# A graph attention layer on one core: the output stores issued by ACT, and SP's loads in a new order

### Which function is being tuned?

```python
h = relu(layernorm(x))                                   # (50000, 128)
hn = (h @ W_node.T).reshape(N, 4, 32); e = (edge_attr @ W_edge.T).reshape(E, 4, 32)
att = sum(concat([hn[src], hn[dst], e], -1) * a, -1)     # (E, 4)
att = where(att > 0, att, 0.2 * att)
m = maximum(segment_max(att, dst), 0); ex = exp(att - m[dst])
denom = segment_sum(ex, dst) + (E - deg)[:, None] * exp(-m)
out = x + segment_sum((ex / denom[dst])[:, :, None] * hn[src], dst)
```

### What does the change do?

The store of the output rows, with its register load and its wait for o, moves from SP's step to the end of ACT's step; ACT also does the first store of the windows and the first two loads of relative rows. SP reads the four edge registers and the node register in one load per step. At the start, the check of the sorted destinations and the last round's starts go from ahead of the first loads to SP's steps 1, 4 and 5; the loads of nodes 0, 1 and 2 now wait for the loaded starts. `STORED` now only sets how many steps the loops of PE and VectorE run.

```diff
-    MULTIPLIED, HELD, WEIGHED, SUMMED, ADDED, STORED = 2, 3, 17, 18, 19, 20
+    MULTIPLIED, HELD, WEIGHED, SUMMED, ADDED, STORED = 2, 3, 17, 18, 19, 21
...
+            def load_registers(s):
+                r, g = s // GB, s % GB
+                sp.wait_ge(starts_loaded, 16 * (r + 2) if 2 <= r < LAST else 48 if r == LAST else 16 * (r + 1))
+                if r < LAST:
+                    sp.wait_ge(starts_ready, r + 1)
+                    sp.load(start_registers + [node_register], starts[0:1, r, g, 0:GU + 1])
+                else:
+                    sp.load(start_registers, starts[0:1, r, g, 0:GU])
...
-                    sp.wait_ge(starts_ready, r + 1)
-                    sp.load([node_register], starts[0:1, r, s % GB, 4:5])
...
-                sp.wait_ge(starts_loaded, 16 * (r + 2) if r < LAST else 32)
-                sp.load(start_registers, starts[0:1, r, s % GB, 0:GU])
...
-            sp.wait_ge(pad_stored, 32)
-            sp.dma_start(sorted_rows, ...).then_inc(sorted_loaded, 16)
             store_starts(0)
-            load_nodes(0)
-            sp.wait_ge(count_read, 4)
-            sp.dma_start(start_scratch[LAST].unsqueeze(1), first_i[:, LAST:LAST + 1]).then_inc(starts_stored, 16)
-            load_starts(0, 2)
-            load_starts(LAST, 2)
-            load_nodes(1)
-            load_nodes(2)
+            load_starts(0, 1)
             for s in range(AHEAD):
+                load_registers(s)
+                load_nodes(s)
                 load_edges(s)
-            store_windows(0)
-            load_rows(0)
-            load_rows(2)
...
-                s = t - STORED
-                if within(s):
...
-                        sp.load([out_register], starts[0:1, r, s % GB, 4:5])
-                        at = sp.snap(out_register, min_val=0, max_val=rows - P)
-                        sp.wait_ge(out_ready, s + 1)
-                        sp.dma_start(out_rows[bass.ds(at, P), :, :], o[:, s % OR, :, :]).then_inc(out_stored[s % OR], 16)
...
+            store_windows(act, 0)
+            load_rows(act, 0)
+            load_rows(act, 2)
...
+            def store(s):
+                r, _ = part(s)
...
+                    act.wait_ge(starts_ready, r + 1)
+                    act.load([out_register], starts[0:1, r, s % GB, 4:5])
+                    at = act.snap(out_register, min_val=0, max_val=rows - P)
+                    act.wait_ge(out_ready, s + 1)
+                    act.dma_start(out_rows[bass.ds(at, P), :, :], o[:, s % OR, :, :]).then_inc(out_stored[s % OR], 16)
...
                 if within(t):
                     relu_nodes(t)
+                if within(t - ADDED):
+                    store(t - ADDED)
```

More of the change, by code:

```diff
@@ L367, in gat_layer @@
     assert UH == P and D == P and 2 * K == P and N == E and STEPS * GU == ROUNDS * C and SHIFT < BETWEEN
-    assert 3 * UH <= 512 and HR == MR == 2 * GB
+    assert 3 * UH <= 512 and HR == MR == 2 * GB and AHEAD + STORED == 3 * GB
     pad_scratch = nc.dram_tensor("padded_dst_scratch", (E + 16,), i32, kind="Internal").ap()
@@ L602, in bank_before, with load_rows, store_windows @@
             return s - 1 if s - 1 + SUMMED > STEPS else s
+        def load_rows(queue, s):
+            r, us = part(s)
+            wait(queue, maskT_ready, s - 2 * RB + 2)
+            queue.wait_ge(rel_stored, 16 * (r + 1))
+            queue.dma_start(rel_row[:, s // 2 % RB, :, :, :].rearrange("n a u e -> n (a u e)"),
+                         rel_scratch[r, us.start * P:(us.start + 2 * GU) * P].unsqueeze(0).broadcast_to([P, 2 * GU * P])
+                         ).then_inc(rel_loaded[s // 2 % RB], 16)
+        def store_windows(queue, r):
+            queue.wait_ge(relbf_ready, r + 1)
+            queue.dma_start(rel_scratch[r].rearrange("(u e) -> u e", u=BU), rel_bf[:, r % 2, :]).then_inc(rel_stored, 16)
+            queue.wait_ge(same_ready, r + 1)
+            queue.dma_start(flag_scratch[r], same[:, r % 2, :].unsqueeze(1).broadcast_to([BU, H, P + 1])
+                         ).then_inc(flags_stored, 16)
         @windows_path.sync
@@ L606, in _ @@
             start_registers = [sp.alloc_register(f"start{u}") for u in range(GU)]
-            node_register, out_register = sp.alloc_register("node"), sp.alloc_register("out_node")
+            node_register = sp.alloc_register("node")
+            def load_registers(s):
[6 more added lines that the diff above has]
+                    sp.load(start_registers, starts[0:1, r, g, 0:GU])
             def load_nodes(s):
@@ L621, in load_edges @@
             def load_edges(s):
-                r, _ = part(s)
                 wait(sp, edge_T, s - ER + 1)
-                sp.wait_ge(starts_loaded, 16 * (r + 2) if r < LAST else 32)
-                sp.load(start_registers, starts[0:1, r, s % GB, 0:GU])
                 for u in range(GU):
@@ L628, in load_edges @@
                     sp.dma_start(ef[:, s % ER, u, :], edge[bass.ds(at, P), :]).then_inc(edge_loaded[s % ER], 16)
[L630 to L637, removed]
             def store_starts(r):
@@ L646, in load_starts @@
                              ).then_inc(starts_loaded, 16)
[L648 to L653, removed]
             def load_flags(r):
@@ L670, in _ @@
             sp.dma_start(span_part(C - 1, C, 1), spans(C - 1, C, E - SPAN)).then_inc(search_loaded[1], 16)
-            sp.wait_ge(pad_stored, 32)
-            sp.dma_start(sorted_rows, bass.AP(tensor=pad_scratch.tensor, offset=pad_scratch.offset,
-                                              ap=[[E // SORTED, SORTED], [1, E // SORTED + 1]])).then_inc(sorted_loaded, 16)
             store_starts(0)
-            load_nodes(0)
-            sp.wait_ge(count_read, 4)
-            sp.dma_start(start_scratch[LAST].unsqueeze(1), first_i[:, LAST:LAST + 1]).then_inc(starts_stored, 16)
-            load_starts(0, 2)
-            load_starts(LAST, 2)
-            load_nodes(1)
-            load_nodes(2)
+            load_starts(0, 1)
             for s in range(AHEAD):
+                load_registers(s)
+                load_nodes(s)
                 load_edges(s)
-            store_windows(0)
-            load_rows(0)
-            load_rows(2)
             def step(t):
@@ L690, in step @@
                 if within(s):
+                    load_registers(s)
                     if s % 2 == 0 and s > 2:
-                        load_rows(s)
+                        load_rows(sp, s)
                     load_nodes(s)
@@ L698, in step @@
                 if t == 1:
-                    load_starts(1, 3)
+                    load_starts(1, 2)
+                    sp.wait_ge(pad_stored, 32)
+                    sp.dma_start(sorted_rows, bass.AP(tensor=pad_scratch.tensor, offset=pad_scratch.offset,
+                                                      ap=[[E // SORTED, SORTED], [1, E // SORTED + 1]])).then_inc(sorted_loaded, 16)
+                if t == 4:
+                    sp.wait_ge(count_read, 4)
+                    sp.dma_start(start_scratch[LAST].unsqueeze(1), first_i[:, LAST:LAST + 1]).then_inc(starts_stored, 16)
+                if t == 5:
+                    load_starts(LAST, 3)
                 if t == 3:
-                    store_windows(1)
+                    store_windows(sp, 1)
                 b, g = t // GB, t % GB
@@ L707, in step @@
                 if g == 1 and 2 <= b + 1 < ROUNDS:
-                    store_windows(b + 1)
+                    store_windows(sp, b + 1)
                 if g == 2 and 1 <= b < ROUNDS:
                     load_flags(b)
-                s = t - STORED
-                if within(s):
-                    r, _ = part(s)
-                    if r == LAST:
-                        sp.wait_ge(out_ready, s + 1)
-                        at = group_base(s % GB) + CHAIN
-                        sp.dma_start(out_rows[at:at + BETWEEN, :, :], o[0:BETWEEN, s % OR, :, :]).then_inc(out_stored[s % OR], 16)
-                    else:
-                        sp.load([out_register], starts[0:1, r, s % GB, 4:5])
-                        at = sp.snap(out_register, min_val=0, max_val=rows - P)
-                        sp.wait_ge(out_ready, s + 1)
-                        sp.dma_start(out_rows[bass.ds(at, P), :, :], o[:, s % OR, :, :]).then_inc(out_stored[s % OR], 16)
-            for t in range(STEPS + STORED):
+            for t in range(STEPS - AHEAD):
                 step(t)
-            for i in range(OR):
-                sp.wait_ge(out_stored[i], 16 * len(range(i, STEPS, OR)))
         @windows_path.gpsimd
@@ L1270, in _ @@
                     act.dma_start(att_col[h * HD:(h + 1) * HD, :], att[h].rearrange("(k j) -> j k", k=3)).then_inc(w_loaded, 16)
+            store_windows(act, 0)
+            load_rows(act, 0)
+            load_rows(act, 2)
+            out_register = act.alloc_register("out_node")
+            def store(s):
+                r, _ = part(s)
+                if r == LAST:
+                    act.wait_ge(out_ready, s + 1)
```

(14 more changed lines are left out.)

### What did one profiled run look like?

The page is one execution under the profiler, slowest core; times in us unless marked ns, Lnnn a source line. Parts: engine busy times, 40 slices in busy tenths (PEclk is TensorE's granted clock), DMA queues, the critical chain, the costliest instruction groups (busy, mean ns, idle before and its releaser), DMA issues.

```text
span 703.1 us, 19973 instructions
## 1 busy us (share of the span) xinstructions
PE 605.7 (86%) x5707; PEld 585.9 (83%) x5707; DVE 540.1 (77%) x1785; ACT 475.3 (68%) x1373; POOL 459.0 (65%) x493
## 2 busy tenths in 40 slices
PE   0139798998998999989999899899987999989974
PEld 0129787897988989989898898898987989989963
DVE  1335464978979799897988879678887699897996
ACT  0047789776797677986778767587685677987400
POOL 2677777777777777777777767757677477771000
PEclk9999999998999899998999989798998899999958
DMA  2477767678877887888787877778777677876333
GB/s 47 96 165 191 152 171 151 163 179 173 214 167 185 215 171 196 196 177 208 171 206 196 180 192 185 176 181 170 193 195 175 179 200 187 207 196 167 106 97 92
DMA packets 210438, 120.70 MB, mean 172 GB/s; under 512 B 79334, under 2 KB 195978, under 8 KB 210314
## 3 DMA queue, kind: packets, MB, share of 16 engines
q1 hardware_dynamic: 194184, 89.25, 51.0%
q0 software_dynamic: 15232, 29.85, 20.2%
q10 hardware_dynamic: 914, 0.33, 0.2%
HBM read 89.61 MB, written 29.95 MB: 170 GB/s over the span
## 4 chain that ended last, share of the span: by engine, by line
PE 48%; DVE 13%; DMA 12%; SPq 10%; issue 8%; ACT 7%; POOL 1%; DVEq 0%; ACTq 0%
PE p_out L1367 11%; PE p_h L1377 10%; PE p_att L1400 8%; PE p_node L1412 4%; PE p_att L1440 4%; PE p_src L1407 4%; DMA dst_win<-padded_dst_scratch,first_i 4%; SPq L628 4%; ACT rs L1276 3%; PE p_att L1396 3%; DMA out_dram<-o 3%; DVE o L1040 3%; PE p_h L1384 2%; DMA first_edge_scratch<-first_i 2%; DMA hs<-in_dst_dram 2%
## 5 line engine op out<-in xcount | busy, mean ns | idle before, releaser
L780 POOL DMA_INDIRECT xs<-in_x_dram,idx x448 | 432.0, 964 | 158.6 <-issue 152.2
L1276 ACT ACTIVATE rs<-xs,negmean 128x128 f32<-128x128 f32 x448 | 145.2, 414 | 66.2 <-DVE negmean L1034 66.1
L1367 PE MATMUL p_out<-v,mask 128*128 128x128 f32 x824 | 138.8, 320 | 29.2 <-DVE o L1040 25.4
L1367 PEld LDWEIGHTS p_out<-v,mask 128*128 128x128 f32 x824 | 119.0, 222 | 33.1 <-DVE o L1040 27.3
L1300 ACT COPY hs<-p_h 128x528 f32<-128x528 f32 x112 | 67.1, 599 | 113.7 <-PE p_h L1377 99.8
L1283 ACT ACTIVATE rn<-xn,negmean 128x128 f32<-128x128 f32 x448 | 142.9, 402 | 0.0
L1377 PE MATMUL p_h<-w_h,rsT 128*128 128x132 f32 x896 | 141.4, 309 | 0.0
L1377 PEld LDWEIGHTS p_h<-w_h,rsT 128*128 128x128 f32 x896 | 130.7, 221 | 0.0
L1400 PE MATMUL p_att<-w_tgt,rnT 128*128 128x4 f32 x896 | 122.2, 260 | 0.0
L1400 PEld LDWEIGHTS p_att<-w_tgt,rnT 128*128 128x128 f32 x896 | 115.5, 201 | 0.0
L1040 DVE TENSOR_TENSOR o<-p_out,xn 128x512 f32<-128x512 f32 x103 | 70.2, 682 | 45.8 <-PE p_out L1367 24.3
(11 more groups left out here) (164 smaller groups left out, 611.6 us busy)
## 6 DMA issues: line engine op xcount, KB each, us to landing
xn<-in_x_dram SPq DMA_DIRECT2D x104, 256.0 KB
out_dram<-o SPq DMA_DIRECT2D x104, 256.0 KB
ef<-in_edge_attr_dram SPq DMA_DIRECT2D x448, 32.0 KB
rel_row<-relative_node_scratch SPq DMA_DIRECT2D x56, 256.0 KB
xs<-in_x_dram,idx POOLq DMA_INDIRECT x448
xn<-in_x_dram SPq DMA_DIRECT2D x8, 176.0 KB
out_dram<-o SPq DMA_DIRECT2D x8, 176.0 KB
same_as_before_scratch<-same SPq DMA_DIRECT2D x14, 64.5 KB
```

The costliest lines, as they stand in the source:

```text
L780: gp.indirect_dma_start(out=xs[:, s % XS, i, :], out_offset=None, in_=x, in_offset=bass.IndirectOffsetOnAxis(ap=idx[:, r % 3, u:u + 1], ax ...
L1276: last = nc.scalar.activation(rs[:, s % SH, i, :], xs[:, s % XS, i, :], ACT.Relu, bias=negmean[:, s % SH, i // 2, 0, i % 2:i % 2 + 1])
L1367: last = nc.tensor.matmul(bank_of_sums(s)[:, i, :], mask[:, s % SH, i, :], v[:, s % SH, i, :], start=True, stop=True)
```

### What were the times without the change?

| what | value |
|---|---|
| median of 3 runs | 705.54 us (700.72 to 712.83) |
| profiled execution, its own time | 704.86 us |
| its span | 703.1 us |
| busy PE, PEld, DVE | 605.7 us, 585.9 us, 540.1 us |
| busy ACT, POOL | 475.3 us, 459.0 us |
| chain of waits: PE, DVE, DMA, SP's queue, "issue", ACT | 48%, 13%, 12%, 10%, 8%, 7% |
| DMA queue q1 (SP's loads and stores) | 194184 packets, 89.25 MB |
| DMA queue q10 (ACT's) | 914 packets, 0.33 MB |

### What was predicted before the run?

The prediction took SP's queue, issuing without a pause, to bound the slow later rounds, with four engines nearly equally loaded elsewhere. About 13 us plus perhaps 3 us off 705.5 us gave 689.5, predicted as 690 us, range 678 to 704.

### What happened to the run time?

Change in run time: -2.5%.

The changed kernel takes 686.61 us (median of 4, 685.14 to 688.9); the kernel before, run beside it, took 707.34 us. The ratio is 0.975, with a 95% interval of 0.970 to 0.979. The profiled execution took 688.9 us, with a span of 687.1 us.

A forecast was written before the change was run, and what follows sets the result against it.

The forecast's parts named there:

- the limit that the forecast named: GpSimd's fetches of the next round already come 42.8 us apart without a pause, limiting later rounds' recovery to about 20 us.
- Slow rounds fall back to PE's pace: Rounds from 401.9 us: two lasting 95.0 us together and one of 48.7 us return to about 43.4 us each, saving about 13 us.
- Perhaps 3 us more from VectorE's waits for stores: VectorE no longer waits for late stores of o, perhaps saving 3 us beyond the slow rounds' gain.
- The head starts some 10 us earlier and that counts for nothing: First ReLUs start some 10 us earlier, without waiting behind SP's twelve edge loads; counted as zero because GpSimd starts no sooner.
- ACT pays 0.94 us a step for the store and has nothing left for jitter: ACT's 4.31 us step grows to about 5.3 us with store and exponentials, just under PE's 5.4 us; little cost by itself.
- the wait for o would be over by then: At ACT's store, o should already be finished, since VectorE adds the outputs while ACT does its ReLUs.
- The other side, ACT's copies delayed and about 722 us: Stores delay ACT's copies out of PSUM, PE waits every step, rounds take 45.8 us, about 722 us; slower by over 2%: 0.08.

### Why was the prediction right?

The time was forecast as 690 us with a range of 678 to 704 us; it came out at 686.6 us. The forecast of the main mechanism held; one cost in it did not arise, one term of zero was slightly too small, and a part of the gain came from PE's busy time, for which the forecast had no term.

The main cause is SP's issue time. In the kernel before, SP's queue issues the loads of a step and the store of o, and from the 13th to the 46th step it took 5.83 us a step, while VectorE's additions, which follow PE, came 5.46 us apart; of those 192 us SP waited for only 5.0 us. So each store came later behind its addition: 7.0 us at the 13th, 19.0 us at the 46th, 21.3 us at most. When that lag had used up the four buffers of o, VectorE waited for late stores, 21.5 us in all, and PE waited for VectorE. The change takes 0.94 us a step for the store from SP and merges its two other register loads; SP then waits 96.9 us for PE, so it is ahead. With the store alone moved to ACT the kernel took 687.8 us; with the store left on SP and only the merged load and the new head, 688.7 us; with the new head alone, 704.4 us, against 708.7 to 708.9 us for the kernel before in those sessions. Splitting one load of SP into four, with the stores on ACT, brought 735.7 us.

Why either relief is enough and both together bring nothing more has two parts. With the store left on SP the queue still took 5.60 us a step against 5.36 us between the additions, but the lag grew to 16.4 us at most and no addition waited for a store before the program ended. With both parts of the change PE's rounds go at the pace of GpSimd, the limit that the forecast named: GpSimd's fetches of the windows, with about 0.3 us between its gathers, come (549.89 - 203.38) / 8 = 43.3 us apart, and PE's rounds (530.50 - 184.82) / 8 = 43.2 us.

- **Slow rounds fall back to PE's pace, about 13 us.** This held: the three rounds lasted 143.7 us before and 129.8 us after, 13.9 us less. That the sum met is in part luck: the first round was forecast at 43.4 us and took 45.8 us, the other two at 86.8 us and took 84.0 us. Of the 13.9 us, 7.7 us are PE's waits for the additions of o, down from 12.6 to 4.9 us. Another 6.0 us are PE's busy time for the same 1226 products, down from 130.4 to 124.4 us at a mean granted clock of 0.91 of full speed instead of 0.87. With the store alone moved it was 123.8 us and with the store left on SP 124.2 us, both at 0.91, so it comes with the relief of SP; why the clock was lower before stays open.
- **Perhaps 3 us more from VectorE's waits for stores.** Those waits went from 21.5 us to none. They are not a second source: the late stores were how SP's lag reached PE, so most of this is inside the 13.9 us. The rest of the profiled gain, 16.0 - 13.9 = 2.1 us, is spread over the other rounds. Between the medians the gain is 707.3 - 686.6 = 20.7 us against the 16 us of the forecast; the two profiled executions, 704.9 us and 688.9 us, do not show the remainder.
- **The head starts some 10 us earlier and that counts for nothing.** The first ReLU began at 31.55 us instead of 43.75, 12.2 us earlier, and by the second round's products the lead was gone (139.2 us against 138.2). GpSimd's fetch of the window indices came at the same time in both, because from 20.4 us on it gathers with only about 0.3 us between two gathers: at 203.38 us after, at 202.21 before. The head alone made the kernel 0.6% faster all the same (0.2 to 1.0%), so zero was a little low for the head by itself. On top of the store's move it added nothing that these runs show.
- **ACT pays 0.94 us a step for the store and has nothing left for jitter.** This step failed, by size: the cost was near zero. The timeline of the changed kernel has ACT's copies of two steps 4.34 us apart with a store between them; before, without one, it was 4.31 us. The store stands behind the step's ReLUs in the program, yet ACT's queue issues it at 502.61, before the first of them runs: the queue is ahead of the engine, and the issue is hidden behind it. That the wait for o would be over by then did not hold everywhere: the store at 381.94 us starts 0.18 us after its o is finished, so the queue was there first.

```profile
500.95 0.60 ACT L1307 COPY hs<-p_h 128x528 f32<-128x528 f32 x1
...
502.61 0.44 ACTq L1277 DMA_DIRECT2D out_dram<-o  x1
502.67 1.30 ACT L1283 ACTIVATE rs<-xs,negmean 128x128 f32<-128x128 f32 x4
...
505.29 0.60 ACT L1307 COPY hs<-p_h 128x528 f32<-128x528 f32 x1 [0.17 <-issue]
```

- **The other side, ACT's copies delayed and about 722 us.** It needed the cost that did not arise.

That the stores' own DMA queue played no part agrees with the Trainium skill, "DMA: Bandwidth & Descriptors", section "Issuing engines are not separate DMA queues": transfers from different engines share the same DMA engines, and spreading them saves only the time the issuing sequencer needs. The runs agree: 688.7 us with the stores on SP's queue, 686.6 us on ACT's. The same section of the Trainium skill calls that time usually small beside the transfer. For a single store that is so here: the one that SP issued at 389.71 us in the kernel before took 0.40 us to issue and 6.45 us until it had landed; the 5.83 us that all issues and register loads of a step took together were a bound of the kernel.

### What carries over to other kernels?

Follow a DMA queue over many steps: add up its issues, register loads and waits for a step and compare the sum with the pace of the engines, and compare the time of a store with the time at which its data was ready. A queue a little slower than the others costs nothing at first; its lag grows until the buffers behind it are used up, and then shows as late buffers on other engines, although no engine's busy share tells of it. A relief need only keep the lag inside the buffers, so here one of two remedies was enough. In this kernel ACT, with steady work of its own, took over the stores at nearly no cost, for its queue issued them while earlier work ran.

### What did the runs show of the hardware?

Five registers loaded by one instruction cost 0.52 us, one register 0.28 us and four 0.31 us (medians), so merging the loads of one and four saved little on the loads themselves; from the 13th to the 46th step the distance of two stores on SP shrank from 5.83 to 5.60 us. The rest of that saving was not taken apart. The load of one window's edge rows, 32 KB, took SP 0.33 us to issue in the median and up to 1.98 us in the kernel before, and a quarter of a step's node rows 0.33 us and up to 4.2 us; what holds the long ones was not tried.
